# A graph kernel's edge pass: hot matrices and mask built in other instructions, three tensors moved to PSUM, SyncE's first-node loads kept over three steps

**Profiler page.** The page is one execution under the profiler, slowest core; times in us unless marked ns, Lnnn a source line. Parts: engine busy times, 40 slices in busy tenths (PEclk is TensorE's granted clock), DMA queues, the critical chain, the costliest instruction groups (busy, mean ns, idle before and its releaser), DMA issues. The chain is left out here.

```text
span 2216.4 us, 34830 instructions
## 1 busy us (share of the span) xinstructions
PE 1574.3 (71%) x8862; PEld 1023.6 (46%) x8901; DVE 1355.7 (61%) x2693; ACT 1030.3 (46%) x2370; POOL 1092.6 (49%) x1178
## 2 busy tenths in 40 slices
PE   6366666666666666666635299859999772999966
PEld 5122222222222222222214288737999762888855
DVE  7799999999999999999967211164100263211115
ACT  3667667767776776776614144233000021222323
POOL 1577777777777777777705523312111036122221
PEclk9698999999999999999965599969999875999988
DMA  7456666656666666666632377552999322666744
GB/s 227 117 159 169 167 167 169 175 162 169 174 166 168 170 174 164 168 176 163 167 97 78 109 222 233 167 199 76 271 278 280 99 63 100 209 216 212 219 145 129
DMA packets 275019, 375.25 MB, mean 169 GB/s; under 512 B 64697, under 2 KB 213491, under 8 KB 274792
## 3 DMA queue, kind: packets, MB, share of 16 engines
q1 hardware_dynamic: 211648, 203.72, 31.7%
q0 software_dynamic: 50208, 141.48, 23.7%
q10 hardware_dynamic: 13078, 29.08, 3.8%
HBM read 247.01 MB, written 127.55 MB: 169 GB/s over the span
## 5 line engine op out<-in xcount | busy, mean ns | idle before, releaser
L548 POOL DMA_INDIRECT f_buf<-ftab,scol x806 | 791.9, 982 | 279.0 <-issue 245.0
L886 DVE TENSOR_TENSOR f_cell_hot<-ps,hots 128x1800 bf16<-128x1800 f32 x155 | 313.7, 2027 | 3.3 <-issue 3.3
L662 PE MATMUL ps<-f_cell_hot,f_src_hot 128*128 128x450 bf16 x816 | 185.0, 359 | 141.6 <-DVE f_cell_hot L886 137.3
L771 ACT ACTIVATE f_rows_to<-iota,f_now_row 128x128 bf16<-128x128 f32 x816 | 249.2, 388 | 9.4 <-issue 9.3
L688 PE MATMUL ps<-f_buf,f_hot_e 128*32 128x272 f32 x1632 | 175.8, 512 | 83.7 <-DVE f_buf L935 82.2
L935 DVE TENSOR_TENSOR f_buf<-f_buf,ps 128x1024 f32<-128x1024 f32 x204 | 234.8, 1212 | 0.3 <-ACT ps L744 0.3
L662 PEld LDWEIGHTS ps<-f_cell_hot,f_src_hot 128*128 128x128 bf16 x816 | 72.5, 99 | 267.2 <-DVE f_cell_hot L886 108.2
L1761 POOL DMA_INDIRECT ys<-y_y,y_to x68 | 66.4, 977 | 202.1 <-DVE y_y L1850 191.7
L1094 PE MATMUL ps<-g_loaded,nb_parts 128*128 128x216 f16 x1500 | 139.6, 256 | 0.0
L1094 PEld LDWEIGHTS ps<-g_loaded,nb_parts 128*128 128x128 bf16 x1500 | 138.8, 98 | 0.0
L1072 DVE TENSOR_TENSOR accT<-accT,ps 128x36 f32 x124 | 23.9, 193 | 181.9 <-PE ps L1094 126.7
(11 more groups left out here) (436 smaller groups left out, 2973.4 us busy)
## 6 DMA issues: line engine op xcount, KB each, us to landing
y_wts<-in_L_ffn_w_dram SPq DMA_DIRECT2D x68, 512.0 KB, 4.0
xs<-zero_rows SPq DMA_DIRECT2D x33, 1032.0 KB, 21.2
counts<-f_stage SPq DMA_DIRECT2D x51, 450.0 KB, 3.5
x_wts<-in_L_ffn_expert_w_dram SPq DMA_DIRECT2D x84, 256.0 KB, 3.5
xs<-zero_rows SPq DMA_DIRECT2D x51, 403.1 KB
g_loaded<-counts ACTq DMA_DIRECT2D x10, 1350.0 KB, 13.7
f_buf<-ftab,scol POOLq DMA_INDIRECT x806
y_xr<-xs SPq DMA_DIRECT2D x34, 258.0 KB, 3.8
```

The source lines that it names most:

```text
L548: nc.gpsimd.indirect_dma_start(out=buf[u][:, j, :], out_offset=None, in_=s.ftab, in_offset=bass.IndirectOffsetOnAxis(ap=s.scol[:, b * CB + ...
L662: last = nc.tensor.matmul(cells[k % 2], src_hot[:, j, :], cell_hot[:, j, :], start=j % GC == 0, stop=j % GC == GC - 1)
L771: nc.scalar.activation(rows_to[:, j, :], s.iota[:], ACT.Abs, bias=now_row[b.side][:, half * n + j:half * n + j + 1])
L886: nc.vector.tensor_tensor(cell_hot[:, k * UC:(k + 1) * UC, :], bc(numbers, 1, UC), bc(now, 2, CELLS), ALU.is_equal).then_inc(last_ready if ...
```

**Timings so far.**

| what | us |
|---|---|
| median of 3 executions (2214.24 to 2214.91) | 2214.74 |
| the profiled execution | 2218.17 |
| its span, first to last instruction | 2216.4 |
| VectorE busy in the span | 1355.7 |
| GpSimd busy in the span | 1092.6 |
| TensorE, ScalarE busy in the span | 1574.3, 1030.3 |

**Computes.**

```python
def _L0_gnn_ref(feat, src, dst, W, attn_l, attn_r):
    ft = (feat @ W).reshape(n, H, D)
    a1 = jnp.einsum('nhd,hd->nh', ft, attn_l)
    a2 = jnp.einsum('nhd,hd->nh', ft, attn_r)
    e = jax.nn.leaky_relu(a1[src] + a2[dst], negative_slope=ALPHA)
    m = jax.ops.segment_max(e, dst, num_segments=n)
    ex = jnp.exp(e - m[dst])
    s = jax.ops.segment_sum(ex, dst, num_segments=n)
    msg = ft[src] * (ex / s[dst])[:, :, None]
    out = jax.ops.segment_sum(msg, dst, num_segments=n)
    return jax.nn.elu(out.reshape(n, H * D))
...
x = x + _L0_gnn_ref(_layernorm(x), src, dst, ...)
x = x + _L0_ffn_ref(_layernorm(x)[None], ...)[0]
x = x + _L1_gnn_ref(_layernorm(x), W_self, W_neigh, b, src, dst)
x = x + _L1_ffn_ref(_layernorm(x)[None], ...)[0]
```

**Patch.**

- `cell_hots` is written as one tensor_scalar of 450 columns for each chunk (L901), four to a unit. It reads the cells' numbers as 16-bit floats from PSUM (`half_numbers`) and compares them with one column of `hots`. It was one tensor_tensor for four chunks, with 32-bit numbers.
- `mask_chunks` writes the "not this node" row of 128 once (`nrow`, L891), drains, and multiplies it into the window test (L893), whose numbers lie in PSUM. `own_window` and `first_node` go, `window` comes.
- `mx` lies in PSUM instead of SBUF (L914, L916).
- The clamp at zero at the end of `arguments` (L929) goes from VectorE to ScalarE: `weigh` takes a Relu of the negated argument into `below` (L755) and then two exponentials with scale -1.
- SyncE loads each batch's first node once, and a step gets the registers of the two steps ahead (L632 on). Ahead of the loop's body the first two of each four are loaded again.

The core of the diff:

```diff
--- before.py
+++ after.py
@@ -491,10 +491,10 @@
         crow, bmask = two("crow", [128, 128]), two("bmask", [128, W8, CB], BF16)
-        not_near, own_window = sb("not_near", [128, W8, 128], BF16), sb("own_window", [128, W8], F32)
+        nrow, window, not_near = sb("nrow", [128, 128], BF16), sb("window", [128, 1], F32), sb("not_near", [128, W8, 128], BF16)
         chunk_mask = sb("chunk_mask", [128, CB, HEADS], BF16)
         left = two("left", [128, CB, HEADS])
-        mx, own_tops = two("mx", [128, W8]), sb("own_tops", [128, W8, 128], F32)
+        own_tops = sb("own_tops", [128, W8, 128], F32)
         ones = sb("ones", [128, 128], F32)
@@ -504,12 +504,12 @@
         bm, zz, gap = two("bm", [W128, HEADS]), two("zz", [W128, 2, HEADS]), two("gap", [W128, HEADS])
-        z, arg = two("z", [128, CB, HEADS]), two("arg", [128, CB, HEADS])
+        z, arg, below = two("z", [128, CB, HEADS]), two("arg", [128, CB, HEADS]), sb("below", [128, CB, HEADS], F32)
         st, part = two("st", [W128, RW]), sb("part", [128, RW], F32)
...
         fc, drel, crel = sb("fc", [128, NC], F32), sb("drel", [128, NC], F32), sb("crel", [128, NC], F32)
-        bfirst, slot, first_node = [sb(n, [128, NBT], F32) for n in ("bfirst", "slot", "first_node")]
+        bfirst, slot = [sb(n, [128, NBT], F32) for n in ("bfirst", "slot")]
         base = sb("base", [1, NBT], I32)
@@ -528,7 +528,9 @@
         acc, total = ps[:, 5, 0:RW], ps[:, 6, 0:RW]
-        numbers, cfirstw = ps[:, 7, 0:CELLS], ps[:, 7, CELLS:CELLS + NBT]
+        numbers, cfirstw = ps[:, 7, 0:W128], ps[:, 7, CELLS:CELLS + NBT]
+        mx = ps[:, 7, CELLS + NBT:CELLS + NBT + W8]
+        half_numbers = ps[:, 7, W128:W128 + CELLS // 2].bitcast(F16)
         ex = ps[:, 4, 384:384 + CB * HEADS].rearrange("p (j h) -> p j h", h=HEADS)
@@ -613,8 +615,7 @@
 
-                def step(b, nxt, after, later):
-                    at_b, at_nxt, at_after = [start_of(x) if x else None for x in (b, nxt, after)]
+                def step(b, nxt, after, at_b, at_nxt, at_after):
                     if after:
@@ -628,7 +629,17 @@
 
-                each_batch(sp, q, step)
+                with sp.Fori(0, BODIES) as k:
+                    ahead = [Batch(q, k, u) for u in range(BUF + 2)]
+                    at = [start_of(b) for b in ahead[0:2]]
+                    for u in range(BUF):
+                        at.append(start_of(ahead[u + 2]))
+                        step(*ahead[u:u + 3], *at[u:u + 3])
+                ahead = [Batch(q, BODIES, u) for u in range(TAIL)]
+                at = [start_of(b) for b in ahead]
+                for u in range(TAIL):
+                    n = TAIL - u
+                    step(*[ahead[u + z] if z < n else None for z in range(3)], *[at[u + z] if z < n else None for z in range(3)])
                 sp.wait_ge(s.slots_out, q * (16 * NBT) + 16 * NBT)
@@ -741,8 +752,10 @@
                 act.wait_ge(arg_ready, b.count())
-                nc.scalar.activation(ex, arg[b.side][:], ACT.Exp).then_inc(ex_ready, 1)
-                nc.scalar.activation(heads[b.slot][:, :, :, HD], arg[b.side][:], ACT.Exp).then_inc(ex_kept, 1)
+                nc.scalar.activation(below[:], z[b.side][:], ACT.Relu, scale=-1.0)
+                act.drain()
+                nc.scalar.activation(ex, below[:], ACT.Exp, scale=-1.0).then_inc(ex_ready, 1)
+                nc.scalar.activation(heads[b.slot][:, :, :, HD], below[:], ACT.Exp, scale=-1.0).then_inc(ex_kept, 1)
 
@@ -847,7 +860,6 @@
                 nc.vector.tensor_scalar(cfirstw, s.f0[:, 0:NBT], turn_at[:], None, ALU.add)
-                nc.vector.tensor_scalar(first_node[:], s.f0[:, 0:NBT], turn_at[:], None, ALU.add)
                 dve.drain()
@@ -876,14 +888,18 @@
                 nc.vector.tensor_tensor(hot_w[b.side][:], crow[b.side][:], first, ALU.is_equal)
-                nc.vector.scalar_tensor_tensor(out=not_near[:], in0=bc(crow[b.side][:], 1, W8), scalar=column(first_node, b), in1=bc(own_window[:], 2, 128),
-                                               op0=ALU.not_equal, op1=ALU.mult).then_inc(near_ready, 1)
+                nc.vector.tensor_tensor(nrow[:], crow[b.side][:], first, ALU.not_equal)
+                dve.drain()
+                nc.vector.scalar_tensor_tensor(out=not_near[:], in0=bc(numbers[:, 0:W8], 2, 128), scalar=window[:], in1=bc(nrow[:], 1, W8),
+                                               op0=ALU.is_equal, op1=ALU.mult).then_inc(near_ready, 1)
 
...
                 at = b.i * CB + k * UC
-                now = s.hots[:, 0, at:at + UC] if isinstance(at, int) else s.hots[:, 0, bass.ds(at, UC)]
-                nc.vector.tensor_tensor(cell_hot[:, k * UC:(k + 1) * UC, :], bc(numbers, 1, UC), bc(now, 2, CELLS), ALU.is_equal).then_inc(last_ready if k == UNITS - 1 else hot_ready, 2 if k == UNITS - 2 else 1)
+                for j in range(UC):
+                    now = s.hots[:, 0, at + j:at + j + 1] if isinstance(at, int) else s.hots[:, 0, bass.ds(at + j, 1)]
+                    last = nc.vector.tensor_scalar(cell_hot[:, k * UC + j, :], half_numbers, now, None, ALU.is_equal)
+                last.then_inc(last_ready if k == UNITS - 1 else hot_ready, 2 if k == UNITS - 2 else 1)
 
@@ -895,9 +911,9 @@
                 dve.wait_ge(spread, b.count())
-                nc.vector.tensor_reduce(mx[b.side][:], wide, AX_X, ALU.max).then_inc(mx_ready, 1)
-                dve.drain()
-                nc.vector.tensor_tensor(own_tops[:], bc(s.ident[:], 1, W8), bc(mx[b.side][:], 2, 128), ALU.mult).then_inc(tops_laid, 1)
+                nc.vector.tensor_reduce(mx, wide, AX_X, ALU.max).then_inc(mx_ready, 1)
+                dve.drain()
+                nc.vector.tensor_tensor(own_tops[:], bc(s.ident[:], 1, W8), bc(mx, 2, 128), ALU.mult).then_inc(tops_laid, 1)
 
@@ -924,9 +940,7 @@
                 dve.drain()
-                nc.vector.tensor_tensor(zb[:], arg[b.side][:], look[:, :, 1, :], ALU.subtract)
-                dve.drain()
-                nc.vector.tensor_scalar(arg[b.side][:], zb[:], 0.0, None, ALU.min).then_inc(arg_ready, 1)
+                nc.vector.tensor_tensor(zb[:], arg[b.side][:], look[:, :, 1, :], ALU.subtract).then_inc(arg_ready, 1)
 
@@ -958,10 +972,13 @@
+            nc.vector.tensor_scalar(window[:], s.part[:, 1:2], 1.0, None, ALU.add)
...
-            nc.vector.tensor_copy(numbers, s.table[:])
+            nc.vector.tensor_copy(numbers, s.table[:, 0:W128])
+            dve.wait_ge(cleared, 1)
+            nc.vector.tensor_copy(half_numbers.bitcast(F32), cell_numbers[:].bitcast(F32))
@@ -969,7 +986,6 @@
             nc.vector.tensor_scalar(of_chunk[:], s.iota[:, 0:CB], chunk[:], None, ALU.is_equal)
-            nc.vector.tensor_scalar(own_window[:], s.iota[:, 0:W8], s.part[:, 1:2], None, ALU.is_equal)
             dve.drain()
```

**Outcome.** New time over old: 0.9896, so faster.

The kernel after takes **2192.38 us** (median of 4, 2188.50 to 2193.25), against 2214.78 before: a ratio of 0.9896, with a 95% interval of 0.9879 to 0.9913. The forecast was 2196.6 in a range of 2187 to 2209. The sum was near; the experiments show that one of its readings was not.

A forecast was written before the change was run, and what follows sets the result against it. It took GpSimd's unbroken issue of gathers, lengthened by holds, to bound the edge pass. Holds -15.7 and start -2.4 made -18.1 us: 2200.1 from the profiled 2218.17, 2196.6 as a median, range 2187 to 2209.

The forecast's parts named there:

- The floor: GpSimd in the edge pass: 16 undisturbed gathers, each with its pause, take 20.02 us a step.
- The step that failed: Edge pass: GpSimd at 20.49 us a step is 0.47 above its floor; VectorE's savings are worth nothing inside the pass.
- The term for the holds: Gathers held by VectorE instructions: 23.1 us removed, 7.4 us staying by chance meetings, so -15.7 us.
- A sign of it: Early steps of the pass: ScalarE waited 2.08 us for a gather, read as the forecast order of waits already seen.
- VectorE is the only bound: Rival, chance 0.02: VectorE alone bounds the pass; 74 us less, 2140 us.
- The start: Ahead of the third batch's gathers: cell_hots savings shorten GpSimd's one wait, -2.4 us (0 to -4).
- The end: After the last gather: steps wait on TensorE and ScalarE, not on cell_hots, so 0.
- VectorE's own step: VectorE in the edge pass: falls from 20.49 to 18.98 us a step, below GpSimd's 20.02.
- the register instructions: Ahead of each of twelve cell_hots compares: at half of 0.16 us each, 1.0 us; VectorE's step still ends below 20.02.
- SyncE at nothing: SyncE's register loads: dropping two of three a step was costed at nothing.
- cell_hots at 0.44 us: VectorE's new compares: 450 2-byte columns from PSUM at two a cycle take 0.44 us each.
- The price from the Trainium skill's table: One cell_hots instruction: about 0.36 us by the table, an estimate that would not move the end of the pass.

The follow-up runs named there:

- e8: Kernel after with a 1280-element memset and a drain on GpSimd ahead of each batch's gathers: 2354.14 us, ratio 1.0608.
- e4: Kernel after in which GpSimd no longer waits for the first bring before the third and fourth batches' gathers: 2187.00 us, ratio 0.9870.
- e12: Kernel of e4 with a batch's hots columns copied to a fixed tile, so the twelve compares need no register instruction: 2187.67 us, ratio 0.9865.
- e2: Kernel after with the old cell_hots, so only the holds are removed: 2217.55 us, ratio 1.0002.
- e5: Kernel before with two more VectorE compares a step (224 4-byte columns) into a tile nothing reads: 2263.16 us, ratio 1.0196.
- e10: Kernel before with a one-element memset on GpSimd, without a drain, ahead of each batch's gathers: 2216.12 us, ratio 0.9996.
- e1: Kernel before with the new cell_hots alone; mask, own_tops and clamp stay: 2241.80 us, ratio 1.0112.
- e9: Kernel after with mx in SBUF again, so own_tops has two SBUF inputs: 2215.17 us, ratio 0.9996.
- e7: Kernel after with six more VectorE compares a step (450 2-byte columns) into a tile nothing reads: 2290.51 us, ratio 1.0325.
- e3: Kernel after with SyncE's three register loads a step in place of one: 2192.25 us, ratio 0.9889.
- e11: Kernel after with a one-element memset on GpSimd, without a drain, ahead of each batch's gathers: 2193.20 us, ratio 0.9893.

**Why the prediction was right, and where it was not.**

**The floor was right.** GpSimd's step without holds was forecast at 20.02 us and is 20.03; e8, e4 and e12 together show that GpSimd sets the pass after the change.

**The step that failed** is "GpSimd is only 0.47 us a step from its own floor, which a less busy VectorE cannot lower", with what was built on it: all of the pass's gain is put to the holds, and VectorE's savings "are worth nothing inside the pass". e2 removes the holds and gains nothing; e5 shows that VectorE's work came through whole in the kernel before. The holds were there, 23.1 us of them, but they alone were no cause of the 20.49. VectorE's step was 20.48 us, worked out from merge to merge, and GpSimd's as long, to 0.02 us. That VectorE needed that long by itself is seen in e2, where the gathers are free of holds and a step from merge to merge is 20.51. A GpSimd that needs 20.02 comes 0.46 us earlier each step beside a VectorE that needs 20.48, until one of its gathers falls under own_tops or the mask and is held to the end of that instruction. So the holds took up the time that GpSimd had over. That this kept the two in step is argued from the equal steps, from e2, where the steps part, and from e5, where the holds grew to 54 us as VectorE's step grew; the last turn of it, a load on GpSimd that shrinks the holds, came to nothing in e10.

**Where the number had luck.** GpSimd never paused in the kernel before, so what its gathers are lengthened by is the stretch less 784 undisturbed gathers with their pauses, whichever engine sets the step: 1004.1 - 784 x 1.251 = 23.3 us. The term for the holds therefore gave the pass's gain without being its cause. It held because the change also relieved VectorE enough to fall below 20.02; by the prediction's account e2 would have gained nearly as much, and it gained nothing.

A sign of it was in the rows: the trace had ScalarE waiting 2.08 us for a gather in some early steps only the earlier trace rows, while a pass set by GpSimd should show such a wait all along. Over the gathers' stretch these waits are 7.7 us in 5 times in the kernel before, and 34.8 in 20 and 79.1 in 32 in the kernel after and in e1, where GpSimd does set it (rows in this order):

```profile
ACT f_left L735 <- DMA f_buf<-ftab,scol: 7.7, 5, 2.1
```

```profile
ACT f_left L746 <- DMA f_buf<-ftab,scol: 34.8, 20, 2.9
```

```profile
ACT f_left L736 <- DMA f_buf<-ftab,scol: 79.1, 32, 3.6
```

**So the gain belongs to neither part.** Relief alone: +25 us, since VectorE then waits for the gathers and its holds fall where they may (49 us of them; why so many, no run shows). Holds alone: 0. Both: -22. The forecast had both in one sum, each with its step (VectorE 18.98, GpSimd 20.02), and the larger of the two is what came out. The rival "VectorE is the only bound" (0.02) had half of it right, and forgot who is next.

**Terms that were mis-sized.** Holds: -15.7 was forecast, -22.7 came; the 7.4 us of holds that were to stay are 742.87 less 784 x 0.947, 0.4 us. The forecast let each remaining instruction meet the gathers by chance. VectorE follows the gathers now, which may fix the places where the two meet; that is argued, and e9's one instruction met them for 0.5 us a step, near what chance gives. The start: -3.4 for a forecast of -2.4. The first gather alone came 1.3 us earlier, and other runs begin between 59.5 and 63.2 us, so that the difference says little. The end: forecast at 0, +2.8 measured. Half of it lies in the last step, 11.5 us from merge to merge where it was 10.1: its 36 matmuls are busy 1.3 us longer, at a granted clock of 0.50, the lower of the two levels (1.2 GHz), where it was 0.67. The first row is of after, the second of before:

```profile
1104.70:1116.20 11.50, 6.93 (x36) 1.83 (x36) 6.66 (x10) 1.31 (x4) 0.00 (x0) 0.50 0.22 60
```

```profile
1129.30:1139.50 10.20, 5.61 (x36) 1.43 (x36) 6.94 (x12) 1.01 (x3) 0.00 (x0) 0.67 0.24 68
```

In the step before it chunk_tops starts 9.8 us after the last gather's start, where it was 7.8: ScalarE waits 2.81 us for that gather to land, and TensorE's spread takes longer. What part of this is the clock's, no run separates.

**VectorE's own step** was forecast at 18.98 us, with 1 us to spare. Its work fell as forecast, but the stalls at the loop's turn cost 35.6/49 = 0.73 us a step. The prediction bounded the register instructions by idle time ahead of each compare; there is none there, and it stands at the loop's turn instead. With the 0.45 us of waiting for gathers taken out, VectorE's step is 19.6 us: 0.45 to spare, not 1. e12 takes 12 register instructions out of a step's list, and the stalls go, so they have to do with that list. Its length alone is not it, since e7 has a longer list and no stalls; the cause stays open.

**SyncE at nothing** was right (e3), and cell_hots at 0.44 us was right. The price from the Trainium skill's table ("VectorE: DVE Perf Modes", The TRN2 errata — SBUF-src ops pay a fixed extra latency per instruction), about 0.36 us as an estimate, was too low against the 444 ns of the row; the cap of two a cycle for a PSUM source, which the Trainium skill states on the same page (Why PSUM operands drop a tier), agrees with it.

**What to carry to other kernels.**

Two engines whose steps agree to 0.02 us are a warning, not two readings of which one is the bound: where one can stall the other, as here, the faster one's stalls can fill up its spare time, and removing them alone then moves nothing. Look also at who waits for whose results: a pass that the gathers set shows their readers waiting all along. Before a cost is put down to a stall, ask what the step would be without it and whether the other engine's step alone is as long; then change both in one go, as each alone can come out at zero or worse. And in a loop, count the instructions that are added without being busy too: an engine's busy time is not its step.

**What the runs showed of the hardware.**

- A single VectorE operand decides over 1% of this kernel: with mx in SBUF the gathers are 24 us longer in all, some 22 of it under own_tops, worked out from the gathers that end 0.82 us behind it (e9); with mx in PSUM own_tops holds none (the kernel after). The Trainium skill's rule ("SBUF — State Buffer", Who interferes with whom), that a VectorE instruction with two SBUF inputs contends with a GpSimd instruction which reads SBUF, agrees with that: a gather reads its row numbers (scol) there. Its remark in the same section, that a tensor_tensor was not seen to stall DMA since the making of descriptors needs the write interface, which it calls inferred, does not hold for these gathers; whether the reading or the descriptors are held, no run tells.
- VectorE took 444 ns for 450 16-bit columns from PSUM. By the earlier trace rows, L395 and L892, a 4-byte column from PSUM takes (1081 - 343)/(896 - 128) = 0.96 ns and the rest of an instruction 220 ns; (444 - 220)/450 is 0.50 ns, an estimate, and two columns in the time of one. These instructions cover 27% of the step and hold no gather: the mean is 948 ns in the kernel after.
- VectorE stalled 2.8 to 3.9 us at 11 of the loop's turns after the change. The queue for instructions moved 56 packets from 200 to 1000 us, and 6 where the stalls are absent (e12). The two go together in every run: 47 to 56 packets where there are stalls, 5 or 6 where there are none (the kernel before, e2, e5, e7, e10, e12). Which engine the packets were for, the rows do not say. The first row is of the kernel after, the second of e12:

```profile
q14 instruction: 56, 0.46, 0.2%
```

```profile
q14 instruction: 6, 0.05, 0.0%
```

- A memset of one element is free between two gathers (88 ns in 0.30). With a drain behind a memset 2.41 us pass to the next gather (e8), without one 0.23 (e11).
- TensorE's granted clock in the pass fell from 0.94 to 0.86 after, with the same matmuls, and to 0.85 in e1; e2, which keeps the old cell_hots, has 0.91 over its stretch. It is 0.86 in e12 too, so the stalls aren't its cause, which stays open. In the pass of the kernel after, which GpSimd sets, it cost nothing that a run shows; at the end it stands beside the 2.8 us.
